# Spreading the first group's keys by ScalarE and VectorE alone

## What was changed

ScalarE copies the high halves to rows 0 and 2 of each stack, and VectorE the low halves to rows 1 and 3. The 32 transfers and their semaphores are gone. Where ScalarE and VectorE waited for the transfers before they wrote over `direct`, ScalarE now waits for the low halves of two rounds before, and VectorE waits for nothing more. The copies keep their place, after the first of a round's three other halves.

```diff
--- before.py
+++ after.py
@@ -233,13 +233,13 @@
             ident_ready = sem("ident_ready")
             x_in = [sem(f"x_in{b}") for b in range(BLOCKS)]
             adj_whole_in = [sem(f"adj_whole_in{i}") for i in range(2)]
-            direct_in = [sem(f"direct_in{i}") for i in range(BLOCKS // 2)]
             projected = sem("projected")
             high_ready = sem("high_ready")
             drained = sem("drained")
 
-            BY_TRANSFER = (2, 3)
-            DIRECT = 16 * len(BY_TRANSFER) * GROUP
+            HIGH_ROWS = tuple(r for r in range(STACK) if K_HALF[r] == 0)
+            LOW_ROWS = tuple(r for r in range(STACK) if K_HALF[r] == 1)
+            SPREAD = len(HIGH_ROWS) * GROUP
             HALF_OF = ((1, 0), (1, 1), (0, 1))
             KEY_PAIRS = BLOCKS // 2
             HALVES = len(HALF_OF)
@@ -326,15 +326,6 @@
                 for b in range(2, BLOCKS):
                     load_x(b)
 
-                def spread_keys(i):
-
-                    sp.wait_ge(drained, key_item(2 * i + 1) + 1)
-                    for r in BY_TRANSFER:
-                        for h in range(GROUP):
-                            sp.dma_start(k_stack[h][r * DK:(r + 1) * DK, ds(2 * i * BANK, 2 * BANK)].bitcast(fp32),
-                                         direct[i % 2][K_HALF[r]][h * DK:(h + 1) * DK, :].bitcast(fp32)
-                                         ).then_inc(direct_in[i], 16)
-
                 def store_halves(b):
                     for o, (w, g) in enumerate(HALF_OF):
                         sp.wait_ge(drained, half_item(b, o) + 1)
@@ -347,7 +338,6 @@
                                  v_staged[b % V_RING]).then_inc(v_stored[b % V_RING], 16)
 
                 for i in range(KEY_PAIRS):
-                    spread_keys(i)
                     store_halves(i)
                     store_v(i)
                     if i == 2:
@@ -417,9 +407,10 @@
                 def spread_high(i):
                     act.wait_ge(high_ready, key_high(2 * i + 1))
                     for h in range(GROUP):
-                        nc.scalar.activation(k_stack[h][0:DK, ds(2 * i * BANK, 2 * BANK)],
-                                             direct[i % 2][0][h * DK:(h + 1) * DK, :], ACT.Copy
-                                             ).then_inc(high_spread, 1)
+                        for r in HIGH_ROWS:
+                            nc.scalar.activation(k_stack[h][r * DK:(r + 1) * DK, ds(2 * i * BANK, 2 * BANK)],
+                                                 direct[i % 2][0][h * DK:(h + 1) * DK, :], ACT.Copy
+                                                 ).then_inc(high_spread, 1)
 
                 def halves_of(b, after_first=None):
                     if b >= 2:
@@ -438,7 +429,8 @@
                 act.wait_ge(bias_scaled, 1)
                 for i in range(KEY_PAIRS):
                     if i >= 2:
-                        act.wait_ge(direct_in[i - 2], DIRECT)
+
+                        act.wait_ge(drained, key_item(2 * (i - 2) + 1) + 1)
                     for par in range(2):
                         high(key_item(2 * i + par), direct[i % 2][0][:, par * BANK:(par + 1) * BANK], bias_k[:, 0:1])
                     halves_of(i, lambda: spread_high(i))
@@ -458,8 +450,9 @@
                 def spread_low(i):
                     dve.wait_ge(drained, key_item(2 * i + 1) + 1)
                     for h in range(GROUP):
-                        nc.vector.tensor_copy(k_stack[h][DK:2 * DK, ds(2 * i * BANK, 2 * BANK)],
-                                              direct[i % 2][1][h * DK:(h + 1) * DK, :]).then_inc(low_spread, 1)
+                        for r in LOW_ROWS:
+                            nc.vector.tensor_copy(k_stack[h][r * DK:(r + 1) * DK, ds(2 * i * BANK, 2 * BANK)],
+                                                  direct[i % 2][1][h * DK:(h + 1) * DK, :]).then_inc(low_spread, 1)
 
                 def halves_of(b, after_first=None):
                     if b >= 2:
@@ -487,8 +480,6 @@
                 dve.wait_ge(bias_in, 64)
                 dve.wait_ge(bias_scaled, 1)
                 for i in range(KEY_PAIRS):
-                    if i >= 2:
-                        dve.wait_ge(direct_in[i - 2], DIRECT)
                     for par in range(2):
                         cols = slice(par * BANK, (par + 1) * BANK)
                         low(key_item(2 * i + par), key_high(2 * i + par), direct[i % 2][1][:, cols],
@@ -614,9 +605,8 @@
                         return
                     h, pair_buf = u % GROUP, u // GROUP % 2 * PAIRED
                     if u == 0 and s == 0:
-                        pe.wait_ge(direct_in[k], DIRECT)
-                        pe.wait_ge(high_spread, GROUP * (k + 1))
-                        pe.wait_ge(low_spread, GROUP * (k + 1))
+                        pe.wait_ge(high_spread, SPREAD * (k + 1))
+                        pe.wait_ge(low_spread, SPREAD * (k + 1))
                     if k == 0 and s == 0 and HALF_UNITS <= u < HALF_UNITS + GROUP:
                         pe.wait_ge(k_in[h], 16 * STACK)
                     if k == 0 and h == 0:
```

## What the kernel has to compute

```python
q = (h @ Wq.T + bq).reshape(n, N_HEADS, D_K)
k = (h @ Wk.T + bk).reshape(n, N_HEADS, D_K)
v = (h @ Wv.T + bv).reshape(n, N_HEADS, D_K)
scores = jnp.einsum('nhd,mhd->hnm', q, k) / jnp.sqrt(jnp.float32(D_K))
scores = jnp.where(mask[None, :, :] == 0, jnp.float32(-1000000000.0), scores)
attn = jax.nn.softmax(scores, axis=-1)
ctx = jnp.einsum('hnm,mhd->nhd', attn, v).reshape(n, D_MODEL)
attn_out = ctx @ Wo.T + bo
h1 = _layer_norm(h + attn_out, ln1_g, ln1_b)
ff = jax.nn.relu(h1 @ W1.T + b1) @ W2.T + b2
h2 = _layer_norm(h1 + ff, ln2_g, ln2_b)
```

## Baseline

| what | value |
|---|---|
| time, median of 3 runs | 2292.86 us (2291.06 to 2293.85) |
| profiled execution's own time | 2294.39 us |
| its span | 2292.6 us |
| PE busy | 2249.2 us (98%) |
| ACT busy | 1924.0 us (84%) |
| DVE busy | 1862.3 us (81%) |
| ACT copies to `k_stack` (L420), 32x1024 | 16 of 1051 ns |
| DVE copies to `k_stack` (L461), 32x1024 | 16 of 808 ns |
| transfers to `k_stack` out of `direct` (L334) | 32 of 128 KB, landing after 4.3 us (median) |
| granted TensorE clock, whole span | 0.994 |
| granted TensorE clock, 75 to 80 us and 80 to 85 us | 0.92 and 0.74 |

### Its profile

One profiled execution on the slowest core, in us unless ns is written; L12 is line 12 of the kernel. 1 busy time (PEld: TensorE's weight loads), 2 busy tenths in 40 slices (PEclk: granted clock), 3 DMA queues, 4 the chain that ended last, 5 costly groups with the idle time before them and its releaser, 6 DMA issues. The chain is left out here.

```text
span 2292.6 us, 50408 instructions
## 1 busy us (share of the span) xinstructions
PE 2249.2 (98%) x19968; PEld 1768.7 (77%) x19968; DVE 1862.3 (81%) x3776; ACT 1924.0 (84%) x2724; POOL 1009.8 (44%) x592
## 2 busy tenths in 40 slices
PE   8999999999999999999899999999999999989997
PEld 4688888888888888888788888888888888757665
DVE  4688888988888889888788888889888888645544
ACT  5499999999999999999899999999999999821221
POOL 6175555555555555553755555555555552000000
PEclk9999999999999999999999999999999999999999
DMA  9642322232222223266332323223222331301110
GB/s 310 217 116 84 87 80 81 80 86 82 83 82 85 82 81 86 85 154 168 107 87 86 86 86 86 80 82 86 82 82 82 86 84 29 96 20 55 56 37 19
DMA packets 152279, 208.80 MB, mean 91 GB/s; under 512 B 16880, under 2 KB 77296, under 8 KB 151280
## 3 DMA queue, kind: packets, MB, share of 16 engines
q1 hardware_dynamic: 151120, 201.39, 30.8%
q0 software_dynamic: 928, 4.19, 0.5%
HBM read 178.26 MB, written 23.07 MB: 88 GB/s over the span
## 5 line engine op out<-in xcount | busy, mean ns | idle before, releaser
L118 POOL TENSOR_SCALAR mask<-adj_part 128x512 bf16<-128x512 int32 x504 | 967.3, 1925 | 890.1 <-DMA adj_part<-in_adj 793.4
L769 DVE CUSTOM_DVE_ANT_0 exps<-score_ps,mask 128x1024 f32<-128x1024 f32 x1024 | 1220.8, 1220 | 49.5 <-PE score_ps L628 27.3
L742 ACT ACTIVATE exps<-exps,neg_max 128x2048 f32<-128x2048 f32 x512 | 1020.6, 1998 | 3.3 <-DVE neg_max L780 3.3
L664 PEld LDWEIGHTS turn_ps<-ident,exps 128*128 128x128 f32 x8192 | 919.1, 140 | 55.1 <-ACT exps L742 2.3
L664 PE MATMUL turn_ps<-ident,exps 128*128 128x128 f32 x8192 | 958.4, 273 | 2.8 <-ACT turned_sb L730 2.5
L730 ACT ACTIVATE turned_sb<-turn_ps 128x512 f32<-128x512 f32 x1536 | 831.0, 597 | 86.5 <-PE turn_ps L664 74.5
L628 PE MATMUL score_ps<-k_stack,q_stack 128*128 128x512 f32 x2048 | 612.3, 420 | 8.1 <-DVE part_max L769 8.1
L680 PE MATMUL turn_ps<-turned_sb,v_sb 128*32 128x256 f32 x8192 | 468.6, 381 | 0.0
L628 PEld LDWEIGHTS score_ps<-k_stack,q_stack 128*128 128x128 f32 x2048 | 336.9, 189 | 124.1 <-issue 54.1
L680 PEld LDWEIGHTS turn_ps<-turned_sb,v_sb 128*32 128x32 f32 x8192 | 253.1, 110 | 175.4 <-issue 21.1
L792 DVE COPY turned_sb<-turn_ps 128x512 f32<-128x512 f32 x512 | 351.2, 686 | 8.4 <-PE turn_ps L664 8.4
(11 more groups left out here) (57 smaller groups left out, 666.2 us busy)
## 6 DMA issues: line engine op xcount, KB each, us to landing
adj_part<-in_adj SPq DMA_DIRECT2D x496, 256.0 KB, 2.8
q_stack<-q_halves SPq DMA_DIRECT2D x256, 64.0 KB, 2.4
q_halves<-turned_sb SPq DMA_DIRECT2D x16, 512.0 KB, 4.5
k_stack<-k_halves SPq DMA_DIRECT2D x16, 512.0 KB, 10.7
exps<-in_x_T SPq DMA_DIRECT2D x8, 512.0 KB, 12.5
k_stack<-exps SPq DMA_DIRECT2D x32, 128.0 KB, 4.3
k_halves<-turned_sb SPq DMA_DIRECT2D x8, 512.0 KB, 5.3
ctx_rows<-ctx_rows_sb SPq DMA_DIRECT2D x64, 64.0 KB, 2.6
```

The lines of the kernel that those rows point to most:

```text
L118: nc.gpsimd.tensor_scalar(mask[buf][:, c * CONV:(c + 1) * CONV], adj_part[c % 2][:, :], 0.0, MASKED, ALU.is_equal, ALU.mult).then_inc(adj_ ...
L664: last = nc.tensor.transpose(bank_of(v, FILLS * k + f)[:, j * P:(j + 1) * P], part[:, kt * P:(kt + 1) * P], ident[:, :])
L742: nc.scalar.activation(exps[s][:, cols], exps[s][:, cols], ACT.Exp, bias=neg_max[:, b, s:s + 1], scale=1.0, accum_out=half_sums[:, b, half ...
L769: nc.vector.tensor_tensor_reduce(out=exps[s][:, part_of(u, k)], in0=score_ps[s][:, :], in1=mask[u // GROUP % 2 * PAIRED + s][:, k * WIDE:( ...
```

## Measured

The kernel now needs 0.83% more time.

| kernel | median | ratio to the kernel before, 95% interval |
|---|---|---|
| before, beside it | 2293.3 us (2291.06 to 2293.85, 4 runs) | 1 |
| changed | 2311.55 us (2309.71 to 2313.34, 4 runs) | 1.0083 (1.0070 to 1.0096) |

What follows compares the result with a forecast made beforehand. TensorE bounds what follows the front, where ScalarE's copies are almost on the path. 14.5 us added, less store waits, starts the last block 9.2 us late; with 3 us for the clock, 2305 us, 2299 to 2311 in 8 of 10 cases.

Steps and rivals of the forecast that it cites:

- Copies on the path: Projection front: four more ScalarE copies a round (4.28 us) free TensorE's bank 4.0 us late, 2.5 in the third; 14.5 us.
- VectorE beside it: Projection front: VectorE's extra copies run beside ScalarE's and should end earlier; no time charged for them.
- Stores given back: Front: without 32 transfers in the in-order queue, ScalarE's store waits of 9.7 and 2.8 us go; later blocks take 6.07 us.
- The clock: TensorE behind four new idles of some 4 us: lower clock may cost about 1.4 us each; 3 us counted in all.

## Afterwards

### Why the prediction was right in its direction and too low

The kernel became 18.25 us slower, 2311.55 against 2293.3 us; 2305 was forecast, and the range ended at 2311. The main cause: in each of the four rounds of the front, ScalarE makes eight copies of 1.05 us in one run where four stood before, and only then rounds out the next high half. VectorE's low half, which frees the PSUM bank that TensorE needs for its next round, comes behind that. TensorE waited about 4 us for the bank in each of the four rounds, and then ran for some microseconds at half its clock.

- **Copies on the path.** The prediction gave ScalarE's copies 0.27 us of room in a round and charged the rest of the added 4.28 us to TensorE, 14.5 us over four rounds. The traces show four waits of 3.97, 3.97, 4.03 and 3.94 us, of which 1.51 us stood there before: 14.4 us. This was right. With ScalarE's half of the change alone the kernel took 2311.87 us, the whole loss. With four copies in their place and four later in the round, on both engines, it took 2286.08 us, and one wait of 0.5 us for a bank was left.
- **VectorE beside it.** Its copies were to end earlier than ScalarE's, and did, but in the first round by 0.06 us only (25.19 against 25.25 us) and in the fourth by 1.89 (78.68 against 80.57). They were free only in that shadow: with VectorE's half of the change alone the kernel took 2300.68 us, against 2294.22 before.
- **Stores given back.** The transfers that went were to save the waits for stores, 5.3 us by the last block. The waits went: ScalarE waited for no store any more, and the last three blocks followed at 6.08 us each, apart from the low clock. In the changed kernel this alone does not show that the transfers were the reason, as its rounds are also longer, and with ScalarE's half alone, where 16 transfers stay, no store was waited for either. With the copies in two runs of four the rounds are short again (12.03 us), no transfer is back, and no wait for a store came.
- **The clock, the step that failed.** The prediction counted 3 us in all for the falls of TensorE's clock after the new idles. It was 8.5 us: the matmuls behind the four waits took 1.77, 1.77, 3.13 and 1.80 us longer than at full clock, with a granted clock of 0.50 in single microseconds behind each. The term was too small twice over. First, the one such fall in the kernel before was put at about 1.4 us, and the trace gives 1.8: its eight projection matmuls from 77.76 us took 5.40 us, where eight at full clock take 3.60 (the line below, from the same trace). That is as much as three of the four new falls cost. Second, the prediction then took about half of four such prices, with no row behind the discount. Four full prices would have been 4 x 1.8 = 7.2 us in place of 3, and the forecast 2309.2 us. Why the third fall lasted longer and cost 3.13 us, no run shows.

```profile
53.52 3.60 PE L369 MATMUL turn_ps<-exps,w_cols 128*128 128x512 f32 x8
```

That the clock's price comes on top of the wait, and is not hidden in it, was tried by itself. With four filler matmuls at the end of each round, which left 0.5 to 0.6 us of the idle in the later rounds, the clock stayed at 1.00 and the kernel took 2303.45 us, 8.1 us less, though the copies were where the change had put them.

The Trainium skill ("TensorE: Matmul & The Clock Gate", section "HAM oscillation — how this bites in real kernels") describes a loop whose wait recurs in each pass, so that TensorE is throttled anew in each, and reckons the cost as half of the throttled time. The trace agrees: four waits, four falls to half clock, and the third, at 0.50 in the microseconds from 63 to 69, cost 3.1 us.

By the trace the terms make 0.3 us of a later start + 14.4 + 8.5 - 5.3 = 17.9 us, and the last block of the front began 18.24 us later. What follows the front took 1871.7 us from its first transposes to its last scores in the changed kernel, 1873.8 before, and 1873.0 to 1875.4 in the six trial kernels: about 2 us may have been given back there in the profiled execution. The two profiled executions differ by 16.7 us (2311.13 and 2294.39); that the medians differ by almost exactly the front's 18.24 us is partly chance.

### What to carry to other kernels

Where an engine that works in order both drains PSUM and does other work, ask of each piece of that work how long it stands ahead of the next drain, not how much there is in a round: with the same eight copies a round, and the transfers gone, the kernel was 18 us slower with the copies in one run and 6 us faster with them in two. A recurring wait of TensorE may cost twice, as the wait and as the half clock behind it: here it did in each of four passes with a wait of 4 us, at 1.8 to 3.1 us a time, and shorter waits brought the clock down in some passes only. And an engine hidden behind a slower one may become the next limit: with both engines' eight copies moved behind the last of a round's three other halves, ScalarE's no longer held the bank up, but VectorE's stood ahead of its drain of the values, and the kernel took 2299.84 us.

### What the runs showed of the hardware that was not expected

- The length of an idle alone does not tell whether the clock falls. With VectorE's copies alone, idles of 3.40 and 2.60 us were followed by 20 matmuls at full speed (8.82 us), one of 2.11 us by 20 that took 10.52 us, and the windows there show a granted clock of 0.50. With the copies behind the last half, idles of 2.82 and 2.48 us brought it down and one of 2.08 did not. The four idles of about 4 us in the changed kernel all brought it down, for 1.8 to 3.1 us of loss.
- VectorE's eight copies took 7.61, 7.01 and 6.58 us in the first three rounds and 5.71 in the fourth, when GpSimd had finished its mask conversions; in the first three GpSimd was busy for 6.6, 6.9 and 4.5 us of them. Whether GpSimd's work slows these copies was not tried by itself.
